# A state-space scan beside a mixture of experts: the skip term and one delta by ScalarE and adding DMAs, and another order of the scans on VectorE

### What is the reference?

```python
xn = _layernorm(x)
# scan, per batch and channel d, with 16 states n
delta = softplus(einsum('bld,kd->blk', xn, W_xproj)[..., :64] @ W_dt.T + b_dt)
h = exp(delta * A) * h + delta * Bmat * xn          # along l
y = einsum('bdn,bn->bd', h, C) + D * xn             # D * xn is the skip term
# experts
moe = sum over the top 2 of 8 experts of prob * (silu(x @ Wg) * (x @ Wu) @ Wd)
shared = sigmoid(x @ Wsg) * (silu(x @ Sg) * (x @ Su) @ Sd)
return x + y + moe + shared
```

### What does the change do?

The skip term is no longer multiplied and added by GpSimd. ScalarE multiplies the transposed `xn` of a batch by D into the buffer `soft` (iterations 3 and 19), and a DMA adds that to the `hc` of step 4 and of step 20, before the pair is added. The two parts of batch 1's delta are added by a DMA too (iteration 9), and `u` of batch 1 is made by one operation (iteration 11) in place of two. VectorE takes the scans of both halves and then both products with C; before, each product followed its scan.

```diff
@@ -50,6 +50,8 @@
 PAIRS = S // 2 - 1
 HS = 4
 
+SKIP = (4, N + 4)
+
 
 def whole(k):
     return FFN[k][0] < FULL
@@ -302,7 +305,7 @@
             load_c(2)
             for m in range(5, WS):
                 load_w(m)
-            sp.dma_start(dsk[:, :], dskip[None, :].to_broadcast([P, H])).then_inc(dsk_in, 16)
+            sp.dma_start(dsk[:, :], dskip).then_inc(dsk_in, 16)
             for k in range(1, NF):
                 s = k - 1
                 if s + 3 < S:
@@ -363,32 +366,26 @@
 
             def add_pair(p):
                 pool.wait_ge(hc_ready, KC * 2 * (p + 1))
+                if 2 * p in SKIP:
+                    pool.wait_ge(skip_in, 16 * (SKIP.index(2 * p) + 1))
                 pool.dma_start(hc[:, (2 * p + 1) % HS, :, :], hc[:, 2 * p % HS, :, :], accum_op=ALU.add)\
                     .then_inc(summed[p % 2], 16)
 
-            def add_delta(kc):
+            def add_delta():
                 pool.wait_ge(soft_ready, KC + 1)
                 pool.wait_ge(z_out, KC)
-                pool.tensor_tensor(delta[half(1, kc)], delta[half(1, kc)], soft[:, kc, :], ALU.add)\
-                    .then_inc(delta_ready, 1)
-
-            def make_u(kc):
-                pool.wait_ge(delta_ready, KC + kc + 1)
+                pool.dma_start(delta[:, :, tokens(1)], soft[:, :, :], accum_op=ALU.add).then_inc(delta_in, 16)
+
+            def make_u():
+                pool.wait_ge(delta_in, 16)
                 pool.wait_ge(xnT_act, NB)
-                pool.tensor_tensor(u[half(1, kc)], delta[half(1, kc)], xnT[half(1, kc)], ALU.mult).then_inc(u_ready, 1)
-
-            def skip_mul(i):
-                t = slice(2 * i, 2 * i + 2)
-                if i == 0:
-                    pool.wait_ge(dsk_in, 16)
-                    pool.wait_ge(xnT_ps, NB)
-                pool.tensor_tensor(xn[:, t, :], xn[:, t, :], dsk[:, None, :].to_broadcast([P, 2, H]), ALU.mult)\
-                    .then_inc(pool_chain, 1)
-
-            def skip_add(i):
-                t = slice(2 * i, 2 * i + 2)
-                pool.wait_ge(pool_chain, i + 1)
-                pool.tensor_tensor(xt[:, t, :], xt[:, t, :], xn[:, t, :], ALU.add).then_inc(skip_ready, 1)
+                pool.tensor_tensor(u[:, :, tokens(1)], delta[:, :, tokens(1)], xnT[:, :, tokens(1)], ALU.mult)\
+                    .then_inc(u_ready, KC)
+
+            def add_skip(b):
+                pool.wait_ge(skip_ready, b + 1)
+                pool.wait_ge(hc_ready, KC * (SKIP[b] + 1))
+                pool.dma_start(hc[:, SKIP[b] % HS, :, :], soft[:, :, :], accum_op=ALU.add).then_inc(skip_in, 16)
 
             pool.memset(warm[:, :], 0.0).then_inc(warm_ready, 1)
             pool.memset(eg[:, :, SM:SM + 1], 1.0)
@@ -408,19 +405,15 @@
                 for m in range(3, CHUNKS):
                     if (m == k + 2 if m < WS else k == first_k(m) - 2):
                         low_w(m)
-                if k in (10, 11):
-                    add_delta(k - 10)
-                if k in (13, 15):
-                    make_u((k - 13) // 2)
+                if k == 9:
+                    add_delta()
+                if k == 11:
+                    make_u()
+                if k - 1 in SKIP:
+                    add_skip(SKIP.index(k - 1))
                 if k % 2 == 0 and k // 2 <= PAIRS:
                     add_pair(k // 2 - 1)
                 hidden(k)
-                if 17 <= k <= 31 and k % 2:
-                    i = (k - 17) // 4
-                    if k % 4 == 1:
-                        skip_mul(i)
-                    else:
-                        skip_add(i)
 
         @block.scalar
         def _(act):
@@ -474,6 +467,7 @@
                 act.wait_ge(z_ps, KC + kc + 1)
                 if kc == 0:
                     act.wait_ge(delta_ready, KC)
+                    act.wait_ge(skip_in, 16)
                 act.activation(soft[:, kc, :], ps[:, Z[1] + kc, :], ACT.Abs).then_inc(act_chain, 1)
                 act.activation(delta[half(1, kc)], ps[:, Z[1] + kc, :], ACT.Relu).then_inc(z_out, 1)
 
@@ -484,6 +478,18 @@
             def soft_log_both():
                 act.wait_ge(soft_exped, KC + 1)
                 act.activation(soft[:, :, :], soft[:, :, :], ACT.Ln, bias=1.0).then_inc(soft_ready, 1)
+
+            def skip(b):
+                if b == 0:
+                    act.wait_ge(dsk_in, 16)
+                    act.wait_ge(xnT_dve, 1)
+                    act.wait_ge(xnT_act, 1)
+                    act.wait_ge(delta_ready, KC)
+                else:
+                    act.wait_ge(delta_in, 16)
+                for kc in range(KC):
+                    last = act.activation(soft[:, kc, :], xnT[half(b, kc)], ACT.Copy, scale=dsk[:, kc:kc + 1])
+                last.then_inc(skip_ready, 1)
 
             def router_exp(b):
                 act.wait_ge(eg_set, 1)
@@ -496,8 +502,10 @@
 
             def decay(s, kc):
                 b, n = s // N, s % N
-                if n == 0:
-                    act.wait_ge(delta_ready, KC * b + kc + 1)
+                if s == N:
+                    act.wait_ge(delta_in, 16)
+                elif s == 0:
+                    act.wait_ge(delta_ready, kc + 1)
                 if s == 0:
                     act.wait_ge(A_ready, 1)
                     act.wait_ge(gate_ready, 1)
@@ -564,6 +572,8 @@
                     decay(k, 1)
                 if k < 4:
                     high_w(k + 3)
+                if k + 1 in SKIP:
+                    skip(SKIP.index(k + 1))
                 if k == 4:
                     high_x(1)
                 if k == 5:
@@ -709,7 +719,6 @@
                 dve.tensor_tensor(units(hid, k), units(ag, k), units(qs, k), ALU.mult).then_inc(hid_last, 1)
 
             def finish(b):
-                dve.wait_ge(skip_ready, 2 * NB)
                 dve.wait_ge(pair_done, N // 2 if b == 0 else PAIRS)
                 if b:
                     dve.wait_ge(y_done, 2)
@@ -748,8 +757,10 @@
                 if s < S:
                     for kc in range(KC):
                         scan(s, kc)
+                    for kc in range(KC):
                         weigh_h(s, kc)
-                        if k == 5:
+                    if k == 5:
+                        for kc in range(KC):
                             low_x(1, kc)
                 else:
                     finish(0)
@@ -974,7 +985,7 @@
                                  wx[R + N:].T], axis=1).reshape(KC, P, PR).transpose(1, 0, 2),
         "wdt": np.concatenate([f(L0_attn_W_dt).T, f(L0_attn_b_dt)[None]]).reshape(R + 1, KC, P),
         "alog": f(L0_attn_A_log).reshape(KC, P, N).transpose(1, 0, 2).reshape(P, KC * N),
-        "dskip": f(L0_attn_D),
+        "dskip": f(L0_attn_D).reshape(KC, P).T,
         "consts": consts,
     }
     arrays = {k: np.ascontiguousarray(v) for k, v in arrays.items()}
```

More of the change, by code:

```diff
@@ L101, in build @@
         A = sb("A", [P, KC * N])
-        dsk = sb("dsk", [P, H])
+        dsk = sb("dsk", [P, KC])
         warm = sb("warm", [P, L], BF16)
@@ L146, in build @@
         dve_chain = sem("dve_chain")
-        pool_chain = sem("pool_chain")
         act_chain = sem("act_chain")
@@ L166, in build @@
         delta_ready = sem("delta_ready")
+        delta_in = sem("delta_in")
         u_ready = sem("u_ready")
@@ L196, in build @@
         skip_ready = sem("skip_ready")
+        skip_in = sem("skip_in")
         y_final = sem("y_final")
```

### What did one profiled run look like?

The page is one execution under the profiler, slowest core; times in us unless marked ns, Lnnn a source line. Parts: engine busy times, 40 slices in busy tenths (PEclk is TensorE's granted clock), DMA queues, the critical chain, the costliest instruction groups (busy, mean ns, idle before and its releaser), DMA issues. The chain is left out here.

```text
span 202.7 us, 2792 instructions
## 1 busy us (share of the span) xinstructions
PE 188.9 (93%) x874; PEld 147.0 (72%) x874; DVE 180.9 (89%) x265; ACT 94.2 (46%) x151; POOL 167.6 (83%) x121
## 2 busy tenths in 40 slices
PE   7799989799999999999999999999999999996983
PEld 2348767576878887787777878787887878775772
DVE  2889999999999799999989898989898989889952
ACT  2599864664267944434334334434352534433110
POOL 1145899998669689999999999999999999998500
PEclk9999999999999999999999999999999999999999
DMA  6916956575642968998867676684737384705033
GB/s 180 339 68 183 394 152 170 141 175 137 133 100 89 224 200 232 295 266 242 209 179 199 194 202 186 170 218 135 180 116 180 113 194 110 171 0 105 3 103 103
DMA packets 16921, 34.43 MB, mean 170 GB/s; under 512 B 1929, under 2 KB 4426, under 8 KB 16906
## 3 DMA queue, kind: packets, MB, share of 16 engines
q1 hardware_dynamic: 14202, 25.86, 40.5%
q0 software_dynamic: 2160, 7.87, 20.6%
q10 hardware_dynamic: 544, 0.52, 0.8%
HBM read 24.93 MB, written 1.18 MB: 129 GB/s over the span
## 5 line engine op out<-in xcount | busy, mean ns | idle before, releaser
L348 POOL TENSOR_TENSOR bx<-u,bb 128x1024 f32<-128x1024 f32 x31 | 86.6, 2795 | 0.0
L673 DVE TENSOR_TENSOR_SCAN ps<-ps,bx 128x512 f32<-128x512 f32 x64 | 78.3, 1223 | 5.6 <-POOL bx L348 5.6
L508 ACT ACTIVATE ps<-delta,A 128x512 f32<-128x512 f32 x64 | 44.3, 692 | 76.7 <-DVE hc L682 75.5
L862 PE MATMUL ps<-w_r,hid 128*128 128x256 f32 (+1 forms) x272 | 65.4, 384 | 5.5 <-POOL hid L362 4.5
L362 POOL TENSOR_TENSOR hid<-ag,qs 128x512 f32<-128x512 f32 (+1 forms) x33 | 55.9, 1695 | 9.5 <-DVE ag L702 9.5
L862 PEld LDWEIGHTS ps<-w_r,hid 128*128 128x128 f32 (+1 forms) x272 | 50.3, 190 | 18.5 <-issue 11.8
L818 PE MATMUL ps<-xh,wg_h 128*128 128x512 f32 x132 | 57.0, 432 | 1.6 <-POOL wg_l L329 0.7
L818 PE MATMUL ps<-xh,wg_l 128*128 128x512 f32 x132 | 52.2, 396 | 0.0
L818 PE MATMUL ps<-xl,wg_h 128*128 128x512 f32 x132 | 52.1, 395 | 0.0
L682 DVE TENSOR_TENSOR hc<-ps,cc 128x512 f32<-128x512 f32 x64 | 44.2, 691 | 2.4 <-PE ps L870 0.2
L329 POOL TENSOR_TENSOR wg_l<-w_r,wg_h 128x512 fp32r<-128x512 f32 (+1 forms) x17 | 26.1, 1534 | 10.7 <-ACT wg_h L454 9.4
(11 more groups left out here) (75 smaller groups left out, 95.9 us busy)
## 6 DMA issues: line engine op xcount, KB each, us to landing
bb<-rows SPq DMA_DIRECT2D x32, 256.0 KB, 4.0
cc<-rows SPq DMA_DIRECT2D x32, 256.0 KB, 4.0
hc<-hc POOLq DMA_DIRECT2D x15, 512.0 KB, 6.0
w_r<-w SPq DMA_DIRECT2D x17, 384.0 KB, 5.6
out<-xt SPq DMA_DIRECT2D x3, 256.0 KB, 2.2
xt<-x SPq DMA_DIRECT2D x1, 512.0 KB, 5.0
xt<-x SPq DMA_DIRECT2D x1, 256.0 KB, 3.2
xt<-x ACTq DMA_DIRECT2D x1, 256.0 KB, 3.6
```

The costliest lines, as they stand in the source:

```text
L348: pool.tensor_tensor(bx[:, s % 2, :, :], u[:, :, tokens(b)], bs[:, None, :].to_broadcast([P, KC, L]), ALU.mult).then_inc(bx_ready, KC)
L508: act.activation(ps[:, DA + kc, :], delta[:, kc, tokens(b)], ACT.Exp, scale=A[:, kc * N + n:kc * N + n + 1]).then_inc(dA_ready, 1)
L673: dve.tensor_tensor_scan(ps[:, DA + kc, :], ps[:, DA + kc, :], bx[:, s % 2, kc, :], 0.0, ALU.mult, ALU.add).then_inc(scanned, 1)
L862: last = pe.matmul(acc(b)[:, j, :], units(hid, k)[:, j * P:(j + 1) * P], w_r[0:rows_used, m % WS, 2 * KC * P:], start=first and j % 2 == 0 ...
```

### What were the times without the change?

| | |
|---|---|
| time | 205.02 us, median of 3 (204.9 to 205.08) |
| profiled execution | 204.88 us, span 202.7 us |
| busy in the span | PE 188.9 us, DVE 180.9, POOL 167.6, ACT 94.2 |
| scan (DVE L673), mean | 1223 ns, x64 |
| product with C (DVE L682), mean | 691 ns, x64 |
| `qs` (DVE L696) and `ag` (DVE L702), mean | 680 and 678 ns |
| pair-adding DMA `hc<-hc`, 512 KB | 6.0 us from issue to landing, x15 |

### What happened to the run time?

The edit saved 0.85% of the run time.

The kernel after takes 202.99 us (median of 6, 202.84 to 204.0), the kernel before 204.94 us in the same comparison: a ratio of 0.9915, with a 95% interval of 0.9904 to 0.9925. It is faster by about 1.9 us, about twice what was forecast.

The account below looks back on a forecast made before the run. The prediction took GpSimd, busy for all 10.50 us of a pair of second-half steps, as the bound. It summed 205.0 - 0.9 - 0.5 + 0.5 = 204.1 us, range 201.8 to 206.8 us.

Parts of the forecast that it names:

- The rival of the prediction: Ring from first product to gate product costs its full 0.65 us in most weight-copy steps, plus DMA waits: about 207 us; slower 0.36.
- GpSimd as the limit: Second half: GpSimd is busy for all 10.50 us of a two-step pair and is the bound where the change acts.
- TensorE's 10.1 us a pair allows at most 0.4 us: With GpSimd down to about 9.3 us a pair, TensorE takes over, capping the gain at some 3 us over eight pairs.
- The ring through ScalarE: First product, decay, weight copy, tanh delay the gate product from 4.2 to 4.85 us into the step; a pair takes 10.35 us.
- 0.1 us in each of nine pairs, 0.9 us: Gain counted for nine two-step pairs with a weight copy in one step: 0.1 us each, 0.9 us in all.
- The end: The last pair of steps gives perhaps 0.5 us more.
- The steps up to 80 us give nothing: Steps up to about 80 us, where GpSimd has idle time, gain nothing.
- The wait for the DMA: Adding DMA takes about 6.0 us to land; GpSimd's pair-add one step later waits for it, costing about 0.5 us in all.

### Why the prediction had the direction right and the size wrong

The cause of the measured gain is that GpSimd lost eight operations of 1.25 us each for the skip term in a half of the kernel where it was busy all the time. With GpSimd relieved, VectorE's old order and no wait for the skip DMA the kernel took 199.30 us, and its gain lies where those operations stood: from k = 15 to 31 it took 79.13 us in place of 85.03, from k = 5 to 15, where batch 1's delta and `u` are made, 54.14 in place of 53.85.

The step of the prediction that failed is the size of the terms in its sum: 0.1 us gained in each of nine pairs, where six gained 0.4, and 0.5 us at the end, where 1.45 were gained; the cost of the wait, 0.5 us, was too small as well (1.1 to 1.5) and hid part of that.

How much that is worth, and what the change takes back, is seen from four combinations of VectorE's order and the wait for the skip DMA, all with GpSimd relieved (without the wait, the skip term is missing from the output):

| | no wait for the skip DMA | with the wait |
|---|---|---|
| product behind its scan (old order) | 199.30 us | 201.81 us |
| both scans, then both products | 201.44 us | 202.99 us (the change) |

Against 204.9 us before, the relief with neither of the two costs is worth 5.6 us. The new order costs 2.1 us without the wait and 1.2 with it, the wait 2.5 us in the old order and 1.5 in the new one (1.1 between the spans of the traces). The change keeps 1.9 us of 5.6. The two costs do not simply add up: in the traces the kernels that issue the second skip DMA earlier wait longer for it, 1.14 us with the change as it is and 2.28 with the old order. The rival of the prediction, that the longer ring costs its full 0.65 us in most steps with a weight copy and the kernel takes 207 us, did not come: the order cost 1.2 us.

**GpSimd as the limit: right.** The order alone, with GpSimd's work kept, took 204.82 us, a ratio of 0.9997, with GpSimd busy for 10.50 of 10.50 us in a pair of steps.

**"TensorE's 10.1 us a pair allows at most 0.4 us": wrong.** It was read from TensorE's busy time, 10.14 of 10.5 us in the kernel before. That is more than its work needs: in three kernels with GpSimd relieved (the old order with and without the wait, and the change as it is but ScalarE's weight copy moved ahead by an iteration) TensorE's transposes of one pair start 9.92 us behind those of the last, with the same matmuls, and in the third of them its pieces follow each other without a gap. So TensorE allows some 0.6 us a pair, and with the old order a pair took 9.85 us by VectorE's starts. A page of the Trainium skill warns of this: "Perfetto Trace Analysis", section "Identifying the Most-Contended Engine", says that matmul busy time is no good measure of how close TensorE is to its roofline, since matmuls are pipelined, and names the busy share of the weight loads as one of two better ones. The traces here agree: the weight loads were busy for 8.30 of 10.50 us (79%) before, and for 8.31 of 9.85 us (84%) with the old order. The page's reason is that pipelined instructions look smaller in the trace; here they looked larger, 10.14 us for work that fits in 9.92.

**The ring through ScalarE: right in kind, too long by 0.2 us a pair.** The forecast said that with both scans first the first product ends later, that decay, weight copy and tanh follow it, and that the gate product has to wait; the trace of the kernel after shows just that, 0.60 us of wait for the tanh in a step with a weight copy. In a step without one the tanh sets the start of `ag` as well, 0.76 us behind `qs` where 0.60 is possible. It put the steps at 5.45 and 4.9 us; they are 5.33 and 4.80. The mis-sized term is the time until the first product is done: 3.05 us forecast, while the decay behind it starts 2.95 us after the first scan (127.81 to 130.76), since two scans with no product between them take 2.25 us (127.81 to 130.06) and not the 2.4 that the forecast implies. The pair therefore came to 10.13 us and gained 0.4 us against 10.53. The forecast's own 10.35 against 10.5 is 0.15, of which the sum counted 0.1.

**"0.1 us in each of nine pairs, 0.9 us": wrong in both factors, by stages.** Six pairs of the second half gained 0.4 us each, 2.4 us in all. The first two of the nine were not at 10.5 us before: four steps there took 20.12 us and take 20.82 after, a loss of 0.7 us. About 0.4 of it is the longer ring; with the old order and GpSimd relieved these steps took 20.42 us, 0.3 us more than before, where one scan waits 0.64 us for bx in place of 0.35. Together that is 1.7 us.

**The end: 0.5 us forecast, 1.45 us measured.** The three steps from k = 28 to 31 took 16.23 us before and 14.78 after. Two of them in a row were slow in the kernel before, 5.57 and 5.74 us, against 4.80 and 4.88 after. The chain of waits of the kernel before goes through GpSimd until 181.4 us, and the last of its bx set the start of the scan there.

**The steps up to 80 us give nothing: right only as a sum.** The first five steps gained 0.65 us: a step takes 4.80 us in the new order and 4.92 in the old in the first three, and the fifth 5.83 in place of 6.12. From k = 9 to 11 another 0.26 us was gained. The steps from k = 5 to 9 between them lost 0.76 us, most of it in the second (8.04 us in place of 7.50), where ScalarE's copy of the gates to `cb` also stands between decay and tanh. The order alone, with GpSimd's work kept, shows the same (25.16 us for the first five steps, 24.60 for the next four), so it is the order that does this. The timeline of the kernel after there:

```profile
57.30 1.27 DVE L692 TENSOR_TENSOR hc<-ps,cc 128x512 f32<-128x512 f32 x2
...
58.01 0.69 ACT L516 ACTIVATE ps<-delta,A 128x512 f32<-128x512 f32 x1 [4.62 <-DVE hc L692]
...
58.63 0.58 ACT L501 ACTIVATE cb<-ps 128x512 f32<-128x512 f32 x1
59.11 0.59 ACT L526 ACTIVATE th<-ps 128x512 f32<-128x512 f32 x1
```

The decay of that step began at 57.31 in the kernel before and begins at 58.01 now, although the scans ahead of it start 0.28 us earlier (55.05 against 55.33).

**The wait for the DMA: 0.5 us forecast, 1.1 us measured between the traces, 1.5 us between the medians.** The forecast set the landing time (6.0 us for an adding DMA of 512 KB) against one step and took the rest for absorbed. Only the first wait was. At the second, the DMA landed 6.6 us after its issue started and the pair-add started at 7.2; GpSimd's wait stood in front of `hid` and `bx`, TensorE and VectorE followed, and the steps behind did not make it up. With the DMA sent to an unused buffer, and no wait for it, the kernel took 201.44 us.

What stays open is why the second skip DMA lands when it does: the pair-add behind it started at 139.37, 139.04 and 139.35 us in three kernels (the change, the old order, the weight copy moved ahead) that had issued it at 132.18, 130.81 and 130.15. The packets in the traces show a part. GpSimd's queue was still moving the pair-add before it until 134.41, 133.37 and 131.75 us, and the skip DMA's own packets started at 134.72, 133.85 and 134.18 and ended some 3.5 to 4 us later. In the first two kernels it thus came right behind the earlier transfer. In the third nothing of that queue moved for 2.4 us, while SyncE's loads moved some 650 KB; that these held it up was not tried.

### To carry to other kernels

When work is taken off the engine that limits a loop, add up the rings of the others as they will run then, instruction by instruction from their starts. TensorE's busy time in a loop that waits for others is no floor: it was 10.14 us a pair here, and the same matmuls took 9.92 where nothing held them up. An order that is free under one limit is paid for under the next: here the same edit measured nothing while GpSimd was the limit and cost 1.2 to 2.1 us when it no longer was. A DMA that replaces an operation has a landing time, and an engine that waits for it in program order holds up everything behind; here that wait grew from 1.14 us to 2.28 when the rest was faster.

### What was not expected of the hardware?

Two scans of 128x512 straight behind each other on VectorE take 2.25 us to the start of the next operation, where scan and product in turn have starts 1.26 and 0.61 us apart. Two scans and two products thus take 3.43 us (127.81 to 131.24 in the kernel after) in place of 3.73 (111.69 to 115.42 with the old order); a step keeps only 0.12 of these 0.30 us, since the tanh then sets the start of `ag`. The second adding DMA of 512 KB landed 6.6 to 8.7 us after its issue in the three kernels that wait for it; the pair-adds of the same size in them took 4.5 to 9.8 us, with medians of 5.2 to 6.4.
